# Half of the second product with S scaled by ScalarE and added by GpSimd, with a reordered end and a shorter branch for tied values

## What was changed

For each tile u of the second step, VectorE now adds only the Rf half of `acc`. ScalarE multiplies the Rb half by its scale into a new buffer `y_back` (`scale_back`), and GpSimd adds that to `hy` (`add_back`). In ScalarE's program the scaling of tile a-1 stands ahead of the copies of tile a; TensorE's next product with S waits for it too, and the row sums wait for GpSimd's addition. At the end VectorE finishes blocks 1 to 3 before it reads the last `acc`, reads that one before it adds `ms` of the last tile, and ScalarE normalizes block 3 before its copies of the last tile. In `mend` the flag isn't loaded a second time, and the nested conditions become a chain of compare-and-branch blocks.

```diff
--- before.py
+++ after.py
@@ -164,7 +164,8 @@
         y_scaled = at("y_scaled", [P, 2, 2 * D], F32, o)
         w12, o = sb("w12", [P, 2, P])
         y_junk = at("y_junk", [P, 2, D], F8, o)
-        w33, _ = sb("w33", [P, 2, P])
+        w33, o = sb("w33", [P, 2, P])
+        y_back = at("y_back", [P, D], F32, o)
         ident, _ = sb("ident", [P, P])
         cand, _ = sb("cand", [P, NSEG, 8])
         top, _ = sb("top", [P, NC])
@@ -220,6 +221,7 @@
         x_loaded = [sem("x_loaded0"), sem("x_loaded1")]
         w_loaded, u_loaded, gb_loaded = sem("w_loaded"), sem("u_loaded"), sem("gb_loaded")
         x_again_loaded, stored = sem("x_again_loaded"), sem("stored")
+        back_scaled, back_added = sem("back_scaled"), sem("back_added")
         y_summed, y_squared, scale_set, y_normed = sem("y_summed"), sem("y_squared"), sem("scale_set"), sem("y_normed")
         s_loaded = [sem("s_loaded0"), sem("s_loaded1")]
         consts_set = sem("consts_set")
@@ -509,6 +511,11 @@
                 if live(n):
                     first_guess(0, n)
                     add_columns(n)
+            def add_back(u):
+                pool.wait_ge(back_scaled, u + 1)
+                pool.wait_ge(acc_read, NT + u + 1)
+                pool.tensor_tensor(hy[:, u, :], hy[:, u, :], y_back[:, :], ALU.add).then_inc(back_added, 1)
+
             def set_scales(n):
 
                 first, last = OUT_ROWS[n]
@@ -554,6 +561,8 @@
             judge(1, 1)
             bracket_guess(1, 3)
             for n in range(5, NT + 8):
+                if n == NT + 7:
+                    add_back(NT - 1)
                 if n - 7 in LAST_OF:
                     set_scales(LAST_OF.index(n - 7))
                 if live(n - 1):
@@ -568,6 +577,8 @@
                     first_guess(1, n)
                 if live(n - 1):
                     bracket_guess(1, n - 1)
+                if live(n - 5) and n - 5 < NT - 1:
+                    add_back(n - 5)
 
         @block.tensor
         def _(pe):
@@ -745,6 +756,7 @@
                 st = st_odd if u % 2 else st_even
                 if half == 0:
                     pe.wait_ge(acc_read, NT + u)
+                    wait(pe, back_scaled, u)
                     pe.wait_ge(z_added, NT)
                     pe.wait_ge(v_done, NT)
                     pe.wait_ge(st_loaded[u % 2], 16 * (u // 2 + 1))
@@ -1055,7 +1067,9 @@
                 sign_sum(1, i, u)
 
             def sum_rows(a):
-                act.wait_ge(acc_read, NT + a + 1)
+                act.wait_ge(back_added, a + 1)
+                if a == NT - 1:
+                    act.wait_ge(z_read, NT)
                 wait(act, y_summed, a)
                 nc.scalar.activation(y_junk[:, 0, :], hy[:, a, :], ACT.Copy, scale=-1.0 / D, accum_out=mean[:, a:a + 1], saturate=False).then_inc(y_summed, 1)
 
@@ -1079,6 +1093,12 @@
                     sum_squares(n - 7)
                 if live(n - 6):
                     sum_rows(n - 6)
+
+            def scale_back(u):
+
+                act.wait_ge(acc_read, NT + u + 1)
+                wait(act, back_added, u)
+                nc.scalar.mul(y_back[:, :], acc[:, D:2 * D], d_b[:, u:u + 1]).then_inc(back_scaled, 1)
 
             exponentials(1, 0)
             copy_means(1)
@@ -1114,8 +1134,17 @@
             for j in range(4):
                 copy_pt(NT, j)
             exponentials(1, 5)
-            for n in range(5, NT + 8):
+            for n in range(5, NT + 4):
                 a = n - 4
+                if n == NT + 2:
+                    last_norm(n)
+                if n == NT + 3:
+                    last_norm(n)
+                    scale_back(NT - 2)
+                    last_norm(n + 1)
+                    sum_squares(NT - 2)
+                    normalize(3)
+                    scale_back(NT - 1)
                 if live(n - 1):
                     evaluate(0, n - 1)
                 if live(n - 2):
@@ -1125,6 +1154,8 @@
                 if live(n - 1):
                     relu_sum(1, 1, n - 1)
                 if live(a):
+                    if a < NT - 1:
+                        scale_back(a - 1)
                     copy_pt(NT + a, 0)
                     copy_pt(NT + a, 1)
                 if live(n - 1):
@@ -1132,7 +1163,11 @@
                 if live(a):
                     copy_pt(NT + a, 2)
                     copy_pt(NT + a, 3)
-                last_norm(n)
+                if n < NT + 2:
+                    last_norm(n)
+            sum_rows(NT - 1)
+            sum_squares(NT - 1)
+            normalize(4)
 
         @block.vector
         def _(dve):
@@ -1375,14 +1410,14 @@
                 row = trp[0][0:1, 0:P] if s and a else ms[0:1, D:D + P]
                 V.tensor_reduce(worst[0:1, k:k + 1], row, AX_X, ALU.max).then_inc(flag_read, 1)
 
-            before_mend = {}
+            before_mend, flag_of = {}, {}
 
             def mask(s, a):
                 k, ga = a % NK, NT * s + a
                 always = ALWAYS_CUT[s]
                 dve.wait_ge(flag_read, ga + 1)
                 flagged = V.value_load(worst[0:1, k:k + 1], min_val=0, max_val=2 * BAD)
-                before_mend[s, a] = nc.cur_bb
+                before_mend[s, a], flag_of[s, a] = nc.cur_bb, flagged
                 dve.br_cmp(flagged, 8 * always + 1, on_true=f"mend_{s}_{a}", on_false=f"keep_{s}_{a}", comp_op="IS_GE")
                 nc.switch_bb(f"keep_{s}_{a}")
                 if always:
@@ -1396,17 +1431,16 @@
 
                 k, always = a % NK, ALWAYS_CUT[s]
                 nc.switch_bb(f"mend_{s}_{a}", parent=before_mend[s, a])
-                mended = nc.cur_bb
-                flagged = V.value_load(worst[0:1, k:k + 1], min_val=0, max_val=2 * BAD)
-                dve.br_cmp(flagged, IS_BAD, on_true=f"retry_{s}_{a}", on_false=f"cut_{s}_{a}", comp_op="IS_GE")
-                nc.switch_bb(f"cut_{s}_{a}")
+                mended, flagged = nc.cur_bb, flag_of[s, a]
+                dve.br_cmp(flagged, IS_BAD, on_true=f"retry_{s}_{a}", on_false=f"cut_{s}_{a}_{always}", comp_op="IS_GE")
                 for i in range(always, max(ROUNDS)):
-                    with ExitStack() as more:
-                        if i > always:
-                            more.enter_context(dve.If(flagged >= 8 * i + 1))
-                        for ins in cut_ties(s, k, i, i + 1):
-                            drained(ins)
-                dve.br(f"keep_{s}_{a}")
+                    nc.switch_bb(f"cut_{s}_{a}_{i}")
+                    for ins in cut_ties(s, k, i, i + 1):
+                        drained(ins)
+                    if i + 1 < max(ROUNDS):
+                        dve.br_cmp(flagged, 8 * i + 9, on_true=f"cut_{s}_{a}_{i + 1}", on_false=f"keep_{s}_{a}", comp_op="IS_GE")
+                    else:
+                        dve.br(f"keep_{s}_{a}")
                 nc.switch_bb(f"retry_{s}_{a}", parent=mended)
                 if s == 0:
                     drained(V.memset(lo[:, k, :], 0.0))
@@ -1438,13 +1472,16 @@
                     V.tensor_tensor(y, acc[:, D:2 * D], y, ALU.add).then_inc(acc_read, 1)
                 else:
                     y = hy[:, u, :]
-                    dve.wait_ge(z_read, u + 1)
-                    seq.step(V.scalar_tensor_tensor(y, acc[:, 0:D], d_f[:, u:u + 1], y, ALU.mult, ALU.add))
-                    V.scalar_tensor_tensor(y, acc[:, D:2 * D], d_b[:, u:u + 1], y, ALU.mult, ALU.add).then_inc(acc_read, 1)
+                    dve.wait_ge(z_read, min(u + 1, NT - 1))
+                    V.scalar_tensor_tensor(y, acc[:, 0:D], d_f[:, u:u + 1], y, ALU.mult, ALU.add).then_inc(acc_read, 1)
 
             def add_z(a):
                 dve.wait_ge(ax_done, 4 * (NT + a) + 4)
-                dve.wait_ge(z_added, NT)
+                if a < NT - 1:
+                    dve.wait_ge(z_added, NT)
+                else:
+                    dve.wait_ge(acc_read, 2 * NT)
+                    dve.wait_ge(back_added, NT)
                 V.scalar_tensor_tensor(hy[:, a, :], ms[:, 0:D], p_inv[:, a % NK:a % NK + 1], hy[:, a, :],
                                        ALU.mult, ALU.add).then_inc(z_read, 1)
 
@@ -1509,7 +1546,7 @@
             search(1, 2)
             add_z(0)
             mask(1, 1)
-            for n in range(5, NT + 5):
+            for n in range(5, NT + 4):
                 if n > 5:
                     if live(n - 4):
                         read_flags(1, n - 4)
@@ -1523,10 +1560,10 @@
                     search(1, n - 2)
                 if n == NT + 2:
                     finish(0)
-                if n == NT + 3:
-                    finish(1)
-                    finish(2)
-            finish(3)
+            for n in (1, 2, 3):
+                finish(n)
+            read_acc(1, NT - 1)
+            add_z(NT - 1)
             finish(4)
             last_block = nc.cur_bb
             dve.br("all_done")
```

## The computation

```python
# h = relu(layernorm(x)); X = Xf = Xb = Xa = h; N = 2048, D = 256; S = adj + eye(N)
Rf = S / S.sum(axis=1, keepdims=True)
Rb = S / S.sum(axis=0)[:, None]
Z = 0
for s in range(2):
    logits = (Xa @ W1) @ W2 @ (Xa @ W3).T
    # keep the largest entries of each row until their softmax mass reaches 0.9, softmax over these
    A = masked_softmax(logits, keep)
    Xf, Xb, Xa = Rf @ Xf, Rb @ Xb, A @ Xa
    Z = Z + (Xf @ U1[s] + Xb @ U2[s] + Xa @ U3[s])
Y = h + Z
out = x + (Y - mean(Y)) / sqrt(var(Y) + 1e-5) * gamma + beta
```

## The kernel as it stood

| | |
|---|---|
| time before, median of 3 (lowest to highest) | 970.31 us (967.66 to 971.87) |
| the profiled execution: its own time / its span | 972.43 / 969.0 us |
| TensorE matmuls, busy | 823.4 us (85%) |
| VectorE, busy | 753.5 us (78%) |
| ScalarE, busy | 551.7 us (57%) |
| GpSimd, busy | 537.6 us (55%) |
| VectorE, busy in the 280 us from 600 to 880 us | 244.6 us |
| TensorE matmuls, busy in the same stretch | 240.2 us |
| match_replace over 2048 columns, x36 | 81.9 us, 2276 ns each |
| each half of the reading of `acc` in the second step, x16 | 484 ns |

### Profiler output for the unedited kernel

One profiled execution on the slowest core, in us unless ns is written; L12 is line 12 of the kernel. 1 busy time (PEld: TensorE's weight loads), 2 busy tenths in 40 slices (PEclk: granted clock), 3 DMA queues, 4 the chain that ended last, 5 costly groups with the idle time before them and its releaser, 6 DMA issues. The chain is left out here.

```text
span 969.0 us, 14152 instructions
## 1 busy us (share of the span) xinstructions
PE 823.4 (85%) x4326; PEld 690.6 (71%) x4326; DVE 753.5 (78%) x1966; ACT 551.7 (57%) x745; POOL 537.6 (55%) x1391
## 2 busy tenths in 40 slices
PE   0896999999998989989968498979969897959993
PEld 0775888778887778779867476858758775748773
DVE  6668899989998898424556779989798998879753
ACT  2365567666676664337765476757747774843104
POOL 3015554556545652135887658885858886755101
PEclk9987999999999999979989799998979998979997
DMA  5039667776676744000000242120222220722301
GB/s 182 1 127 284 197 185 219 206 227 208 196 218 195 242 149 109 1 1 1 1 1 1 94 168 88 61 114 1 88 88 88 87 87 5 269 88 84 113 22 44
DMA packets 25299, 109.98 MB, mean 113 GB/s; under 512 B 2944, under 2 KB 10880, under 8 KB 19072
## 3 DMA queue, kind: packets, MB, share of 16 engines
q1 hardware_dynamic: 22912, 92.23, 26.3%
q0 software_dynamic: 2304, 16.78, 8.9%
HBM read 73.35 MB, written 35.65 MB: 112 GB/s over the span
## 5 line engine op out<-in xcount | busy, mean ns | idle before, releaser
L1003 ACT COPY pt<-trp 128x512 f32<-128x512 f32 x128 | 72.3, 588 | 238.9 <-PE trp L774 178.4
L983 ACT ACTIVATE junk<-e,tr 128x2048 fp8e4<-128x2048 f32 x64 | 128.1, 2001 | 30.1 <-POOL tr L309 27.6
L788 PE MATMUL ms<-xa,pt 128*128 128x256 f32 x512 | 126.1, 397 | 5.4 <-ACT pt L1003 5.4
L991 ACT ACTIVATE junk<-e,tr 128x2048 fp8e4<-128x2048 f32 x64 | 128.3, 2005 | 3.5
L788 PE MATMUL ms<-hy,pt 128*128 128x256 f32 x512 | 115.9, 379 | 0.8 <-ACT pt L1003 0.8
L788 PEld LDWEIGHTS ms<-xa,pt 128*128 128x128 f32 x512 | 98.1, 199 | 21.6 <-issue 9.2
L774 PE MATMUL trp<-ident,e 128*128 128x128 f32 x512 | 73.5, 284 | 43.7 <-DVE p_inv L1393 42.3
L1265 DVE MAX8 cand<-win 128x8 f32<-128x128 f32 x512 | 105.3, 279 | 2.2
L788 PEld LDWEIGHTS ms<-hy,pt 128*128 128x128 f32 x512 | 94.8, 190 | 13.4 <-issue 1.2
L774 PEld LDWEIGHTS trp<-ident,e 128*128 128x128 f32 x512 | 63.0, 146 | 56.6 <-DVE p_inv L1393 47.2
L1254 DVE SCALAR_TENSOR_TENSOR win<-e,tr 128x1024 f32<-128x1024 f32 x64 | 82.8, 1294 | 18.1 <-POOL tr L309 16.3
(11 more groups left out here) (228 smaller groups left out, 2093.1 us busy)
## 6 DMA issues: line engine op xcount, KB each, us to landing
s_rows<-in_adj_dram SPq DMA_DIRECT2D x16, 1024.0 KB, 8.6
st_store<-st_hi SPq DMA_DIRECT2D x32, 512.0 KB, 3.2
st_store<-st_lo SPq DMA_DIRECT2D x32, 512.0 KB, 4.1
colacc<-in_adj_dram POOLq DMA_DIRECT2D x16, 1024.0 KB, 11.1
st_even<-st_store SPq DMA_DIRECT2D x8, 2048.0 KB, 7.7
st_odd<-st_store SPq DMA_DIRECT2D x8, 2048.0 KB, 7.9
x_in<-in_x_dram SPq DMA_DIRECT2D x2, 1024.0 KB, 7.1
x_again<-in_x_dram SPq DMA_DIRECT2D x1, 2048.0 KB, 11.2
```

Source lines behind the costliest of these rows:

```text
L788: last = nc.tensor.matmul(ms[:, 0:D], pt[:, j % 2, b, :], rhs[:, i, :], start=(i == 0), stop=(i == NT - 1))
L983: nc.scalar.activation(junk[:, :], e[:, k, :], ACT.Relu, bias=tr[:, k, 0:1], scale=-1.0, accum_out=gs[:, k, 0:1], saturate=False).then_inc ...
L991: nc.scalar.activation(junk[:, :], e[:, k, :], ACT.Sign, bias=tr[:, k, 0:1], scale=-1.0, accum_out=gs[:, k, 1:2], saturate=False).then_inc ...
L1003: nc.scalar.copy(pt[:, j % 2, :, :], trp[j % 2][:, :]).then_inc(pt_copied, 1)
```

## On the chip

The edit saved 0.85% of the run time.

| | before | after |
|---|---|---|
| time, median (lowest to highest) | 969.51 us (967.66 to 971.87, 4 runs) | 962.98 us (962.83 to 963.29, 4 runs) |
| profiled execution: time / span | 972.43 / 969.0 us | 962.84 / 961.0 us |
| VectorE busy | 753.5 us | 747.4 us |
| ScalarE busy | 551.7 us | 557.6 us |
| GpSimd busy | 537.6 us | 550.4 us |

The ratio of after to before is 0.9915, 95% interval 0.9895 to 0.9936: faster by 0.85%.

What follows compares the result with a forecast made beforehand. Two nearly level paths were taken to bound the kernel, VectorE's work and the ring, with the ring binding where VectorE waits for GpSimd's guess. Terms -1 +2.5 -3 -4 gave -5.5 us: 965 us, range 960 to 970.5.

Steps and rivals of the forecast that it cites:

- the reordered end: End of the kernel: last add of ms, reads of acc and block of three rows move ahead; -4 us after later copies.
- the shorter branch: Four entries into the tie branch, all on the chain of waits: one load and nested conditions go, jumps stay; -3 us.
- The copies on the ring: First copy of a tile starts 0.2 to 0.5 us later; the chain passes such copies about six times: +2.5 us.
- the ring: Mask, transposes, copies, products, sums, guesses, search: said to bind where VectorE waits for GpSimd's guess, nearly level with VectorE's work.
- the shorter reads: Last tiles before 912 us, where VectorE runs without a wait: two half-reads of 0.48 us saved, -1 us.
- The handover at the last tiles: Copies wait for read and scaling: +0.9 us at the last tile, +0.4 at the tile before.
- VectorE's wait for GpSimd's guess: On the ring, 8.8 us in 7 places before; a shorter VectorE was said to gain nothing there.
- The rival forecast: Copies 1 us later at all 15 tiles, a guess delayed: 12 to 15 us lost, 8 gained; slower by over 0.5%: 0.09.

## Afterwards

### Why the prediction came out right, and which of its terms were off

The prediction was 965 us, range 960 to 970.5; 962.98 was measured, against 969.51 before. The direction held, and one of its terms, the reordered end, carried the result. That the total came within 2 us was partly luck: the end gave more than forecast, the shorter branch gave its share only because of where its code happened to lie, and 1.6 us of the difference between the two profiled executions lie outside the span, where the prediction had nothing.

**The end was the main cause.** At the end of the kernel, VectorE and ScalarE now do all that doesn't need the last products before these are done; the prediction took 4 us from it. With the reordered end alone the kernel took 965.35 us against 972.15 (ratio 0.9926, interval 0.9905 to 0.9947), 6.8 us, where the whole change brought 6.5 by the medians (ratio 0.9915). Before, VectorE was finishing an earlier block when the last products ended at 954.4 us, and added them at 957.4; then came two reads of acc, and ScalarE normalized the block of three rows ahead of the last squares. With those done ahead, the last add starts as the products end, and 5.0 us instead of 8.8 lie between it and the last finish. The prediction had 2.5 us for this last stretch, the two reads and the three rows, and 3.8 went. For the whole change the term was thus too small by 1.2 us (5.2 against 4), because one part was not seen: in the trace of before GpSimd's three small operations for the last row took 2.5 us, from 961.54 to 964.09, while VectorE was finishing that block; after, with VectorE idle, they took 1.1 us, from 955.12 to 956.22.

**The shorter branch: -3 us was predicted. It gives about that, or it loses up to 7 us at one entry, depending on where the code lies.** Four tiles enter the branch for tied values. Around these entries VectorE's idle time fell from 13.9 to 9.7 us. From the mask of tile 2 to that of tile 14 the changed kernel took 309.2 us instead of 311.7; without the split, and with the code moved so that the loss told next is absent, it was 309.2 as well, against 312.6 with the reordered end alone. But with the branch alone the kernel was slower, 974.36 us against 972.15 (ratio 1.0035): at the branch of tile 4 VectorE lost 7 us more than before. The prediction held that the jumps keep their cost. That step was wrong in general and right in the changed kernel by chance of position: with 16 instructions that never run put ahead of the branches, the changed kernel took 968.93 us against 971.32, ratio 0.9978 instead of 0.9915, and with 32 such instructions the kernel with the end and the branch went from a ratio of 0.9944 to 0.9897. The instructions run are the same; the position of the code isn't. From 636 to 656 us six packets of instructions were moved where the loss is, and three or four where it isn't. The Trainium skill, "Runtime: NRT & Kernel Launch", section "Instruction fetch mechanics", says that most engines hold two blocks of 16 KiB of instructions and that "a taken branch whose target isn't in the current 2-page window forces a DMA fetch of the target page before execution can continue". The trace agrees as far as it goes: two or three packets more of instructions beside 4.5 to 7 us lost within the branch and on the way back. That the branch of tile 4 lay across such a block is inferred, as no row shows an address.

**The copies on the ring: +2.5 us was predicted, and the runs don't agree on a size.** ScalarE now scales half of acc ahead of its copies of the transposed tile. Each copy does start later: in the twelve tiles from 600 to 890 us the first copy started 0.17 us ahead of VectorE's first read of acc to 0.75 us behind it, and now starts 0.93 to 0.94 us behind it. Tile by tile this is 0.2 to 0.65 us later, and 1.1 in one. What the ring makes of it isn't settled. With the end and the shorter branch, and no loss at tile 4, the ring took 309.2 us from the mask of tile 2 to that of tile 14 with the split and without it; within the stretch the split was up to 0.9 us behind, and in the last tiles, where VectorE runs without waiting, it won this back. By this pair the two predicted terms for the ring, -1 for the shorter reads and +2.5 for the copies, are together 0. With the split alone the same stretch took 315.9 us, against 311.7 before and 312.6 with the reordered end alone. About 2 of the 4.2 us against before lie in two tiles with a lower granted clock (0.86 and 0.87 against 0.89 and 0.93), and whether the split brings that was not tested.

**The handover at the last tiles: +1.3 us was predicted, +1.5 measured.** The copies of the last tiles wait for VectorE's read and ScalarE's scaling. From the mask of tile 14 to the last add the changed kernel took 44.2 us, the kernels with the reordered end and VectorE's two reads 42.7.

**The split gains nothing.** It moves half of the reading of acc from VectorE to ScalarE and GpSimd. As predicted, VectorE's wait for GpSimd's guess takes up what it was relieved of: 8.8 us became 14.2, and 14.1 with the split alone, which took 974.48 us against 972.15 (ratio 1.0014, 0.9999 to 1.0028). The end and the branch without it, and with the code moved, took 960.54 us against 971.32, ratio 0.9897 (0.9863 to 0.9932), beside 0.9915 for the whole change. These intervals overlap, so that the cost of the split in the time itself is not shown; the 1.5 us in the trace of the last tiles are.

The rival forecast, 975 us because every copy starts a full 1 us later, failed at its first condition: eleven of the twelve copies measured start 0.2 to 0.65 us later.

### What to carry to other kernels

Look first at what stands between the last product and the last store, and move ahead whatever doesn't need that product: this was most of the gain here (0.74% of 0.85%), and a plain order of the programs brought it. Moving work away from an engine that waits on a ring gained nothing here, as the ring itself was not shorter; read the wait that would grow. Where an engine branches to code far away, some instructions more or less ahead cost or saved 4.6 to 6 us here, so time such a change also with some instructions that never run put in, before it is judged.

### What the runs showed of the hardware that was not expected

Position of code. The same executed instructions took 4.6 us less with 32 unexecuted ones put ahead of them in VectorE's program, and in the other kernel some 6 us more with 16. At the return from the shorter branch of tile 4 the idle time was 0.4 us, or 2.9, 5.6 and 5.9 us.

GpSimd's small operations beside VectorE. The three for the last row, before:

```profile
961.54 0.56 POOL L518 TENSOR_SCALAR sq_sum<-sq_sum 128x1 f32<-128x1 f32 x1 [2.84 <-ACT y_junk L1065]
962.18 1.26 POOL L519 TENSOR_TENSOR rstd<-sq_sum,power 128x1 f32<-128x1 f32 x1
963.53 0.56 POOL L520 TENSOR_TENSOR sq_sum<-mean,rstd 128x1 f32<-128x1 f32 x1
```

and after:

```profile
955.12 0.19 POOL L525 TENSOR_SCALAR sq_sum<-sq_sum 128x1 f32<-128x1 f32 x1 [9.68 <-ACT y_junk L1079]
955.39 0.56 POOL L526 TENSOR_TENSOR rstd<-sq_sum,power 128x1 f32<-128x1 f32 x1
956.03 0.19 POOL L527 TENSOR_TENSOR sq_sum<-mean,rstd 128x1 f32<-128x1 f32 x1
```

In the first case VectorE ran a multiplication and two additions of 0.96 us each beside them, in the second none. The Trainium skill, "SBUF — State Buffer", section "SBUF: two separate sides", says that a VectorE operation with two SBUF inputs and a GpSimd operation that reads SBUF lock each other out for a whole instruction. The rows agree with it (0.56 against 0.19 us), but no run here took only this apart. The same is seen once on the ring, in the trace of before:

```profile
569.18 2.35 DVE L1391 SCALAR_TENSOR_TENSOR e<-e,t_star 128x2048 f32<-128x2048 f32 x1
569.24 2.35 POOL L303 TENSOR_TENSOR guess_pad<-hi,lo 128x2 f32<-128x2 f32 x1
573.30 2.00 ACT L983 ACTIVATE junk<-e,tr 128x2048 fp8e4<-128x2048 f32 x1 [2.75 <-POOL tr L309]
```

In the seven other traces this operation ran ahead of VectorE's and took 0.19 or 0.20 us. Here it stands on the chain of waits, and the stretch from the mask of tile 1 to that of tile 2 took 28.6 us instead of 26.7. Such a meeting comes from the timing of one execution and says nothing of the change.

Time outside the span. In every execution the time is above the span by 3.3 to 3.7 us for the kernel before and for the reordered end alone, and by 1.75 to 1.9 us for the five others and the changed kernel. So 1.6 us of the 9.6 between the two profiled executions lie outside the span. With the branch alone and with the split alone the median span grew by 3.9 and 4.0 us (972.6 and 972.7 against 968.7), while the time grew by 2.2 and 2.3: the time hides part of what they lost within the span. What sets the part outside was not tested.
